# A step of eight slots: other places for ScalarE's and TensorE's pieces

## The edit

The slots at which pieces stand become tables, and the numbers in them change. On ScalarE the row distance goes from slot 0 to slot 1, behind the first column distance and tent; norm1 from 1 to 3, the halves of asp from 3 and 5 to 3 and 7, the second half of bsp from 4 to 5, the second z copy from 4 to 3, the sigmoids from 2 and 3 to 3 and 4; offset_high and the last column distance stand in slot 7 instead of 6. On TensorE the last spread goes from slot 6 to 7, the second projection from 3 to 2, the offset taps from slots 1 to 4 into 1 to 3, the second small matmul of the norms, kernels and dynamic weights from slot 2 to 4, and the convolution taps from 3, 3 and 3 in slots 5, 6 and 7 to 2, 2 and 5. On VectorE dyn_split goes from slot 3 to 2 and the norms' scale from 6 to 4. The instructions are the same.

```diff
@@ -87,11 +87,22 @@
 
 
 
-SPREAD_AT = {1: 0, 2: 1, 3: 2, 5: 3, 6: 4}
-OFF_TAPS = ((), (0, 3), (1, 4), (6, 2), (5, 7, 8), (), (), ())
+SPREAD_AT = {1: 0, 2: 1, 3: 2, 5: 3, 7: 4}
+DIST_AT = {1: 0, 2: 1, 3: 2, 5: 3, 7: 4}
+ROW_DIST_AT, ROW_TENT_AT, OFFSETS_AT, OFFSET_HIGH_AT, TURN_AT = 1, 1, 4, 7, 6
+Z_OUT_AT = (1, 3)
+RESIDUAL_AT = (0, 0, 0, 0, 0, 0, 0)
+NORM1_AT, A_HIGH_AT = 3, (3, 7)
+NORM2_AT, B_HIGH_AT = 0, (2, 5)
+SIGMOID_AT = (3, 4)
+GATE_AT, SPLIT_AT = 1, 2
+SMALL_AT = (1, 4)
+KERNELS_AT = 3
+SCALE_AT = 4
+OFF_TAPS = ((), (0, 3, 1), (4, 6), (2, 5, 7, 8), (), (), (), ())
 EARLY_CONV_TAPS = ((0,), (3,), (1,), (4, 6), (2,), (5,), (7,), (8,))
-CONV_TAPS = ((), (), (), (), (), (0, 3, 1), (4, 6, 2), (5, 7, 8))
-Z_AT = (0, 3)
+CONV_TAPS = ((), (), (), (), (), (0, 3), (1, 4), (6, 2, 5, 7, 8))
+Z_AT = (0, 2)
 STATS1 = ((0, 5), (0, 6), (0, 7), (1, 1), (1, 3), (1, 5), (1, 6))
 NORM1 = {3: (3, 0), 6: (3, 1), 0: (2, 2), 1: (2, 3)}
 NORM2 = {2: (1, 0), 4: (1, 1), 5: (1, 2), 6: (1, 3)}
@@ -611,18 +622,18 @@
                         for k in OFF_TAPS[h]:
                             offset_tap(g2, k)
 
-                    if b == 0 and is_pair(q + 1) and h in (1, 2):
-                        (gn2_mean if h == 1 else gn2_var)(q + 1)
-                    if b == 2 and is_pair(q + 3) and h in (1, 2):
-                        (gn1_mean if h == 1 else gn1_var)(q + 3)
-                    if b == 3 and is_pair(q + 3) and h in (1, 2):
-                        (hidden if h == 1 else kernels)(q + 3)
-                    if b in (4, 5) and is_pair(q + 3) and h in (1, 2):
-                        dyn_weights(q + 3, 2 * (b - 4) + h - 1)
+                    if b == 0 and is_pair(q + 1) and h in SMALL_AT:
+                        (gn2_mean if h == SMALL_AT[0] else gn2_var)(q + 1)
+                    if b == 2 and is_pair(q + 3) and h in SMALL_AT:
+                        (gn1_mean if h == SMALL_AT[0] else gn1_var)(q + 3)
+                    if b == 3 and is_pair(q + 3) and h in SMALL_AT:
+                        (hidden if h == SMALL_AT[0] else kernels)(q + 3)
+                    if b in (4, 5) and is_pair(q + 3) and h in SMALL_AT:
+                        dyn_weights(q + 3, 2 * (b - 4) + SMALL_AT.index(h))
                     if is_pair(q + 2):
                         for k in (CONV_TAPS if q >= 0 else EARLY_CONV_TAPS)[h]:
                             conv_tap(q + 2, b, k)
-                    if h == 6 and g2 is not None:
+                    if h == TURN_AT and g2 is not None:
                         turn_offsets(g2)
                     if b == 1 and h == 6 and is_pair(q - 1):
                         turn_result(q - 1)
@@ -805,18 +816,18 @@
                 first, second = ((q + n[b][0], n[b][1]) if b in n and is_pair(q + n[b][0]) else None
                                  for n in (NORM1, NORM2))
                 for h in range(2 * RPS):
-                    if h == 6 and g2 is not None:
+                    if h == OFFSET_HIGH_AT and g2 is not None:
                         offset_high(g2)
-                    if h in (2, 3) and is_pair(q + 3) and b in (4, 5):
-                        sigmoids(q + 3, 2 * (b - 4) + h - 2)
+                    if h in SIGMOID_AT and is_pair(q + 3) and b in (4, 5):
+                        sigmoids(q + 3, 2 * (b - 4) + SIGMOID_AT.index(h))
                     if g1 is not None:
-                        if h in SPREAD_AT:
-                            column_distance(g1, SPREAD_AT[h])
-                            column_tents(g1, SPREAD_AT[h])
-                        if h == 0:
+                        if h in DIST_AT:
+                            column_distance(g1, DIST_AT[h])
+                            column_tents(g1, DIST_AT[h])
+                        if h == ROW_DIST_AT:
                             row_distance(g1)
-                        if h - 1 in Z_AT:
-                            for j in z_groups(g1)[Z_AT.index(h - 1):Z_AT.index(h - 1) + 1]:
+                        if h in Z_OUT_AT:
+                            for j in z_groups(g1)[Z_OUT_AT.index(h):Z_OUT_AT.index(h) + 1]:
                                 projected(g1 // BANDS, j)
                     if h == 3:
                         if b == 0 and is_pair(q + 1):
@@ -824,15 +835,15 @@
                         if b == 2 and is_pair(q + 3):
                             gn1_sd(q + 3)
                     if second:
-                        if h == 0:
+                        if h == NORM2_AT:
                             norm2(*second)
-                        if h in (2, 4):
-                            b_high(*second, h // 2 - 1)
+                        if h in B_HIGH_AT:
+                            b_high(*second, B_HIGH_AT.index(h))
                     if first:
-                        if h == 1:
+                        if h == NORM1_AT:
                             norm1(*first)
-                        if h in (3, 5):
-                            a_high(*first, h // 2 - 1)
+                        if h in A_HIGH_AT:
+                            a_high(*first, A_HIGH_AT.index(h))
                 if g2 is not None:
                     masks(g2)
                 if is_pair(q - 1) and b == 1:
...
+                    if h == RESIDUAL_AT[b]:
+                        if is_pair(before[0]):
+                            residual(*before)
...
-                    if h == 3 and b == 3 and is_pair(q + 3):
+                    if h == KERNELS_AT and b == 3 and is_pair(q + 3):
                         kernels(q + 3)
-                    if b in (5, 6) and h in (1, 3) and is_pair(q + 3):
-                        (gate if h == 1 else dyn_split)(q + 3, b - 5)
-                    if h == 6:
+                    if b in (5, 6) and h in (GATE_AT, SPLIT_AT) and is_pair(q + 3):
+                        (gate if h == GATE_AT else dyn_split)(q + 3, b - 5)
+                    if h == SCALE_AT:
```

More of the change, by code:

```diff
@@ L1079, in _ @@
                     row_offsets(g1)
[L1080 to L1083, removed]
                 for h in range(2 * RPS):
-                    if h == 4 and g2 is not None:
+                    if h == RESIDUAL_AT[b]:
+                        if is_pair(before[0]):
+                            residual(*before)
+                        if b == 0 and is_pair(q + 1):
+                            stats2(q + 1)
+                    if h == OFFSETS_AT and g2 is not None:
                         offsets(g2)
@@ L1094, in _ @@
                         hidden(q + 3)
-                    if g1 is not None and h == 1:
+                    if g1 is not None and h == ROW_TENT_AT:
                         row_tents(g1)
```

## What the kernel has to compute

```python
x = x + dynamic_conv(group_norm(x))       # weights: sigmoid(fc2(relu(fc1(mean))) . cog_weight) * weight
g = group_norm(x)
om = conv3x3(g, w_off) + b_off            # 27 maps: 9 row offsets, 9 column offsets, 9 masks
dy, dx, m = om[:, :9], om[:, 9:18], sigmoid(om[:, 18:])
sampled = bilinear(g, rows + ky + dy, cols + kx + dx) * m
y = einsum('nckhw,ock->nohw', sampled, w) + b
x = x + relu(batch_norm(y))               # statistics over all images and pixels
```

## Where the time went without the edit

| | before |
|---|---|
| median of 3 runs | 2023.34 us |
| profiled execution: time / span of its slowest core (core 3) | 2020.9 / 2019.1 us |
| spans of the 8 cores | 1982.2 to 2019.1 us |
| granted TensorE clock, core 3 (all cores) | 0.869 (0.869 to 0.894) |
| TensorE busy | 1738.4 us (86%) |
| VectorE busy | 1505.3 us (75%) |
| ScalarE busy | 1294.7 us (64%) |
| GpSimd busy | 674.2 us (33%) |
| chain that ended last | PE 61%, DVE 14%, issue 12%, ACT 10% |

### Profiler output for the unedited kernel

How to read it: one execution, slowest core, us unless ns; L and a number is a source line. 1 busy time by engine, 2 the same in 40 slices (tenths; PEclk the granted TensorE clock), 3 DMA queues, 4 the chain that set the end, 5 groups by cost and what they waited for, 6 DMA issues and landing times.

```text
span 2019.1 us, 118961 instructions; the slowest of 8 cores (1982.2 to 2019.1 us)
## 1 busy us (share of the span) xinstructions
PE 1738.4 (86%) x53926; PEld 1195.9 (59%) x53926; DVE 1505.3 (75%) x2739; ACT 1294.7 (64%) x2276; POOL 674.2 (33%) x601
## 2 busy tenths in 40 slices
PE   4888989898898989998888898989989898898873
PEld 2446666565666666665566666666666666666652
DVE  5547787778877787887677787787777777877775
ACT  3466666666666766676566666676766667656652
POOL 5333333333333333333333333333323333322210
PEclk9778888899988988999798887998888899988895
DMA  5232231222223122222222222232222312211124
GB/s 142 50 108 51 59 86 54 81 59 87 55 63 87 55 83 58 79 64 63 74 60 85 51 63 83 56 85 59 87 54 58 86 55 59 72 37 52 45 81 140
DMA packets 116820, 142.62 MB, mean 71 GB/s; under 512 B 27601, under 2 KB 105361, under 8 KB 114261
## 3 DMA queue, kind: packets, MB, share of 16 engines
q1 hardware_dynamic: 116309, 134.94, 23.5%
HBM read 33.48 MB, written 48.17 MB: 40 GB/s over the span
## 4 chain that ended last, share of the span: by engine, by line
PE 61%; DVE 14%; issue 12%; ACT 10%; DMA 1%; SPq 1%; DVEq 0%; ACTq 0%
PE Vs L579 24%; PE Cv L485 12%; PE Ob L516 10%; PE Db L556 7%; DVE prod L1034 5%; ACT dist L781 3%; DVE rel L1010 3%; ACT xn L721 3%; PE Ob L544 2%; PE Cv L458 2%; PE Zp L533 2%; DVE st L891 2%; ACT xn L706 1%; ACT z L760 1%; PE Cv L447 1%
## 5 line engine op out<-in xcount | busy, mean ns | idle before, releaser
L1034 DVE TENSOR_TENSOR prod<-Vs,wy 120x432 f32<-120x432 f32 x896 | 504.8, 599 | 363.2 <-PE Vs L579 362.3
L579 PE MATMUL Vs<-z,xw 32*56 32x48 f32 x32256 | 703.3, 230 | 46.3 <-issue 43.5
L579 PEld LDWEIGHTS Vs<-z,xw 32*56 32x56 f32 x32256 | 579.3, 143 | 248.5 <-issue 199.9
L1043 DVE TENSOR_REDUCE yp<-prod 120x16 f32<-120x864 f32 x448 | 470.9, 1051 | 11.6
L781 ACT ACTIVATE dist<-Db 128x448 f32<-128x448 f32 (+1 forms) x560 | 278.9, 498 | 162.4 <-PE Db L556 156.0
L485 PE MATMUL Cv<-asp,dw 128*64 128x448 f16 x2520 | 333.6, 372 | 10.7 <-DVE xa L964 4.8
L516 PE MATMUL Ob<-bsp,woff 128*32 128x224 f16 x5376 | 289.9, 309 | 58.9 <-issue 55.2
L789 ACT ACTIVATE xw<-dist 128x448 f32<-128x448 f32 (+1 forms) x560 | 302.2, 540 | 17.8
L1265 POOL TENSOR_TENSOR wy<-wy,mask 120x432 f32<-120x432 f32 x112 | 106.5, 951 | 597.9 <-DVE wy L1020 394.9
L773 ACT ACTIVATE rel<-rel 120x432 f32<-120x432 f32 x112 | 63.2, 564 | 359.7 <-DVE rel L1010 359.7
L556 PE MATMUL Db<-oh,sel 128*64 128x224 f16 x2016 | 225.1, 297 | 76.2 <-ACT dist L781 71.4
(11 more groups left out here) (134 smaller groups left out, 1629.4 us busy)
## 6 DMA issues: line engine op xcount, KB each, us to landing
awin<-asp SPq DMA_DIRECT2D x448, 58.0 KB, 2.1
bwin<-bsp SPq DMA_DIRECT2D x448, 58.0 KB, 2.1
xa<-in_x SPq DMA_DIRECT2D x16, 1568.0 KB, 7.6
x<-xn SPq DMA_DIRECT2D x64, 392.0 KB, 2.8
offsets<-om SPq DMA_DIRECT2D x112, 112.0 KB, 1.7
x_own<-xa SPq DMA_DIRECT2D x128, 24.5 KB
y_own<-ysb SPq DMA_DIRECT2D x16, 196.0 KB, 3.1
xa<-x_own SPq DMA_DIRECT2D x4, 784.0 KB, 9.3
```

The lines of the kernel that those rows point to most:

```text
L579: last = mm(dst.rearrange("p (o k r) -> p o k r", o=OWN, k=TAPS)[:, :, k, :], xw[at:at + BC, g % 2, k, PXB * rp:PXB * rp + PXB], z[at:at + ...
L1034: v.tensor_tensor(prod[:, n % 2, i, :, :], Vs[u % 4][0:PXP, 0:m * OWN].rearrange("p (o m) -> p o m", o=OWN), wy[:, g % 2, 2 * rp + i, :, : ...
L1043: v.tensor_reduce(yp[:, q % 2, RPS * b + rp, :, :], prod[:, n % 2, :, :, :], AX.X, ALU.add)\
```

## Measured

The kernel now needs 6.2% less time.

The changed kernel takes 1897.86 us (median of 4 runs, 1893.37 to 1916.62) against 2021.57 us for the kernel before in the same series: ratio 0.938, 95% interval 0.935 to 0.940, or 124 us less.

What follows compares the result with a forecast made beforehand. The prediction took TensorE's work plus its gaps to bound the kernel. From 2023 us it took 130 us off for gaps and added 50 us (norm matmul 20, clock 30): 1943, say 1945 us, range 1895 to 1990.

Steps and rivals of the forecast that it cites:

- The second half: TensorE over the whole kernel: its work does not change, only the gaps in it can.
- the largest gap: Head of a step, before spread 1: TensorE's waits for the column distance, 71.4 us, mostly go: -70 us.
- the two terms: Head of a step: -70 us for column distance waits, -20 us for steps where norm pieces held ScalarE back.
- The gap ahead of the first offset tap: TensorE waits there for VectorE's far; about 0.8 us more convolution work beside it gives -40 us.
- All gaps together: TensorE's gaps, from column distance, norm pieces and first offset tap: -130 us in the sum.
- The clock was put at +30 us: TensorE's granted clock, 0.869 on this core: denser work may be granted less, +30 us.
- The group norms' second matmul in slot 4: ScalarE waits for it in slot 3, table load behind: 32 steps at 0.7 us, +20 us.
- The rival named: Slot 3's root wait delays norm1 and high halves; spread 4 and convolution stall, clock takes gains: 2035 us; slower 0.08.

Runs made afterwards that it cites:

- Three parts of the change: Against the kernel before: row distance in slot 1 alone, ratio 0.953; new tap tables alone, 0.954; only the other places new (row distance and taps as before), 0.963.

## Looking back

### Why the prediction was right on the time and wrong on the way to it

The main cause of the 124 us is that TensorE's granted clock falls less often; by the estimates below this gave 58 to 87 us, about half or more, and shorter gaps gave the rest. The change takes idle time out of the head of a step (one of 112 steps, each for one band of 8 rows), where TensorE stood idle for 1 us and more, and the clock fell behind such gaps: between 200 and 1700 us the kernel before had 53 episodes and 344 us of low clock, the kernel after 29 and 136 us. Over the span of the slowest core TensorE's busy time fell by 111 us for the same 53926 matmuls, its idle time by 11 us. That the clock answers to the idle time, and not to something else in the change, was shown by adding work and changing nothing else: with 28 useless matmuls in each step of the kernel before, in the two gaps at its head, the clock of the slowest core rose from 0.869 to 0.950 and the kernel took 1990.95 instead of 2021.39 us, in spite of them. The clock also rose with no matmul added: to 0.926 with ScalarE's row distance alone moved, to 0.919 with the two tap tables alone. It is not the sum of the idle time that tells: that was 280.7 us before and 284.4 us with the tap tables.

The Trainium skill, "TensorE: Matmul & The Clock Gate", Part 1, What's actually happening, says that "the default state is throttled, and activity releases the throttle". The kernel with the useless matmuls (0.950 with more work, 0.869 without) and the low stretches behind the gaps agree with it.

How much of the 124 us is clock and how much is shorter gaps can only be bounded. Over all eight cores, steps that ran wholly at full clock went from 15.59 to 14.98 us (averaged over the seven bands), and all steps from 16.76 to 15.63 us: 0.61 us a step of shorter gaps and 0.52 us of clock, or 68 and 58 us over 112 steps. On core 1 alone the same count gives 63 and 69 us, on the slowest cores (3 before, 4 after) about 45 and 85 us; there one band never ran at full clock before and another did so in one step. The split also depends on the kernel whose price is taken. Before, 3.50 us of low clock made a step 1.17 us longer; after, 1.18 us made it 0.65 us longer. At the price of before, the 2.32 us less are worth 0.77 us a step, 87 us. The kernel with the useless matmuls gives nearly that: they made full-clock steps of the slowest core about 0.56 us longer and all its steps 0.36 us shorter, so 2.94 us less of low clock was worth 0.92 us, and the 2.34 us of the change on the slowest core come to 0.73 us a step, 82 us. These estimates run from 58 to 87 us for the clock.

Point by point:

- The prediction held that TensorE sets the time and that only its gaps can change. The first half is right (86% busy before and after). The second half is the step that failed: the time that the same matmuls took changed, by 111 us.
- ScalarE's row distance ahead of the column distance was named as the largest gap, 70 us of 71.4, with 20 us more for steps in which the norms' pieces of 1.03 us held ScalarE back. The wait did go (it is not among TensorE's waits after). With that move alone the kernel took 1921.84 us, almost 100 us less, more than the gap holds, and the clock rose. Its full-clock steps were 0.36 us shorter, 40 us in all: it was the right place, the gap's own worth was less than half of the two terms, and the rest came with the clock (0.926 instead of 0.869).
- The gap ahead of the first offset tap was put at 40 us, to be closed by nine convolution pairs in the last slot. By the waits it fell from 55.6 to 41.8 us, 14 us. Yet the two tap tables alone brought the kernel to 1927.05 us, with 34.3 us in that gap. Full-clock steps were 0.29 us shorter with them, 32 us in all, not far from the term; most of the other 60 us or so came with the clock (0.919 instead of 0.869).
- All gaps together were to fall by 130 us. Over the span the idle time fell by 11 us, but at half clock little of a gap is left (over all cores, from 200 to 1700 us, TensorE was idle for 3% of the time at half clock and 12% of the time at full clock before), so less low clock shows as more idle time. In full-clock steps, over all cores, TensorE's idle time fell from 1.82 to 1.29 us a step, 59 us, and the steps got 68 us shorter: about half of the term. New waits stand elsewhere: gaps of the samples under issue grew from 43.5 to 99.2 us. That a faster TensorE comes sooner to VectorE and ScalarE, which are no faster, fits this, but no run shows it.
- The clock was put at +30 us, on the argument that denser TensorE work may be granted less. It has the wrong sign: denser work got 0.934 instead of 0.869, an estimated 58 to 87 us of time less.
- The group norms' second matmul in slot 4, with ScalarE waiting for it in slot 3, was put at +20 us. ScalarE's waits for it are 64.5 us in all after (22.5 and 9.4 us for one norm, 16.0, 10.3 and 6.3 us for the other), and were 27.5 us before (16.2, 9.4 and 1.9 us). ScalarE's time is not TensorE's, though, and the steps with these norms became shorter (full-clock steps over all cores, first block's norm from 15.5 to 13.7 us, second block's from 17.2 to 16.0 us). What got longer is band 3 (15.6 to 16.2 us), where VectorE waits for the second small matmul of the per-image kernels, which moved to slot 4 as well (12.9 us in all). Whether the term was right stays open, since no run had it alone.

The time of 1945 us was forecast as 110 us gained from gaps and 30 us lost to the clock. Measured: some 40 to 68 us gained from gaps and 58 to 87 us gained from the clock. Two errors of opposite sign met inside the range, near its lower edge of 1895 us; that the time fell within it was in part luck. The forecast gain was 78 us and the measured one 124.

The rival named, that the wait for the root in slot 3 would stall spread 4 and the clock take the rest, did not come: TensorE's idle time ahead of all spreads is 11.0 us in the kernel after (76.2 us before), and ahead of the convolution's main matmuls 11.8 us (10.7 us before).

### What to carry to other kernels

Read the granted clock together with what TensorE did just before it fell. Where two short waits stand close together, taking either of them away may win more than it holds, and the second then wins little; parts of such a change must not be added up (here 4.7, 4.7 and 3.7% one by one, 6.2% together). Measure the steps at full clock for themselves: they show what the gaps alone are worth. A quick test is to fill the suspected gap with matmuls that nobody needs: if the time falls in spite of the added work and the granted clock has risen, the gap was costing clock.

### What the runs showed of the hardware that was not expected

- Low clock comes after the gap and lasts: in the kernel before TensorE was busy for 0.57 us of the stretch from 1040 to 1042 us, its clock fell 2.4 us after that stretch, and stayed at 0.50 for 6.8 us of work.
- Gaps nearly add up, the clock's gain does not. Three parts of the change shortened full-clock steps by 0.36, 0.29 and 0.07 us one by one and by 0.61 us together, while each alone took at least 2.0 of the 2.34 us of low clock a step that all of them took.
- The granted clock has two levels only, 1.00 and 0.50, on every core of the profiled executions. Of 1500 stretches of 1 us in the kernel before, 1097 were at 1.00 and 300 at 0.50, and the rest lay between because the level changed within them. The Trainium skill, "TensorE: Matmul & The Clock Gate", Part 1, Seeing it yourself, tells of a peak-current limit that holds the whole die at 13/16 of the clock once three of its cores run dense matmuls. No such level shows in these eight-core runs, whose denser kernel had 1329 of 1500 stretches at 1.00.
- TensorE stands still at times in the middle of a run of taps, where the program has no wait. In the kernel after, between two parts of an offset tap:
```profile
952.05 0.28 PE L527 MATMUL Ob<-bwin,woff 128*32 128x224 f16 x4 [1.39 <-issue]
```
  Similar gaps of 1 us stand ahead of or within the samples (99.2 us under issue in all, part of it ordinary hand-over). What they wait for stays open; no run was made for it.
